# Two attention layers of an eight-layer kernel: a query-major score pass for the maxima, a key-major pass that gives the exponentials already transposed, and the values as the stationary operand in four column groups

## The chip, the core and the metric

One Trainium2 chip, of which one core is used. The metric is the device time of the whole kernel in microseconds (us), all eight layers in one launch.

## What is computed

The reference runs eight layers on x of 4 sequences by 256 tokens by 256 features, each with a layer norm ahead and a residual behind: RWKV, a mixture of experts (MOE0), Mamba, MOE0 again, attention ATTA, a top-4-of-32 mixture (MOE1), attention ATTB, MOE1 again. The change touches the two attentions. Each has 16 query heads of 16 features and 4 key/value heads, a causal mask, and a softmax over the keys; ATTB adds ALiBi slopes:

```
scores = einsum("bqgsd,bkgd->bgsqk", q, k) * scale
scores = where(causal, -inf, scores)
attn = softmax(scores, axis=-1)
ctx = einsum("bgsqk,bkgd->bqgsd", attn, v)
out = ctx @ Wo + bo
```

## The kernel before

Five queues (PE, DVE, ACT, POOL, SP) each have their own program, written out by hand; semaphores tie them together, and every queue works strictly in its written order. P is 128, a sequence is two tiles (halves) of 128 tokens, and everything of attention is fp32-accurate: queries and keys are taken apart into three bf16 parts each (take_apart, four vector operations, L404 to L407), and six products of parts are stacked along the contraction, 96 rows of Qs and Ks (102 in ATTB, where six more rows carry the ALiBi terms). The parts go through DRAM: SP writes them out (L1833, L1836) and reads them back stacked, six transfers for K (L1844) and six for Q (L1847) for each sequence. POOL does the taking apart for sequences 1 to 3, DVE for sequence 0.

The main loop runs over 64 heads (4 sequences by 16). For each head, PE computes the scores with the queries on the partitions (scores, L714 to L717: a 128x128 block, its mask as a product with the identity, a 128x256 block, its mask), DVE takes two row maxima (maxima, L1438 and L1439), ACT two exponentials with the maximum as bias (exps, L1073 and L1074), PE turns the three 128x128 fp32 blocks (turn, L725), ACT copies them to fp16 as the high part (high, L1082), DVE subtracts to get the low part (low, L1444), and PE multiplies fifteen times with the 17-column value parts (values, L743; the 17th column of ones gives the sum). Scores run two heads ahead of the turn, values two behind. After 16 heads DVE divides (context, L1456 and L1459), PE turns the context (turn_ctx, L692) and projects it (project, L697), and DVE adds it to X (L1430).

Between the heads, `between` puts the steps of the sequence two ahead into each queue (turn_x L448, keys L674, queries L686, values L681, with ACT's copies L891, L1047, L1058, L1053) and the last steps of the sequence before. Sequences 0 and 1 get these steps earlier, inside the layer ahead (`start`), all of them in bank 0. In ATTB, DVE also ends the combine of MOE1 for tiles 4 to 7 (L1608) between heads. DVE's layer norm (L1168 to L1178, with POOL's power L1643) prepares the sequence two ahead.

```
mm(p[:, 0:P], q_[:, 0:P], k_[:, 0:P], start=True, stop=False)
mm(p[:, 0:P], ident_b[:, :], mask_b[:, :], start=False, stop=True)
mm(p[:, P:3 * P], q_[:, P:T], k_, start=True, stop=False)
mm(p[:, 2 * P:3 * P], ident_b[:, :], mask_b[:, :], start=False, stop=True)
```

In a call of mm, the second argument is the stationary operand and the third the moving one. In the rows of the trace a fp32 product that is no transposition stands as two matmul instructions.

## Time and profile before

| what | value |
|---|---|
| median of 3 runs | 1029.17 us (1024.91 to 1030.07) |
| span of the profiled execution | 1022.8 us (no other time is recorded for it) |
| busy: PE / DVE / ACT / POOL | 77% / 59% / 35% / 34% of the span |
| ATTA, first score to last residual | 406.3 to 515.3 us |
| ATTB, first score to last residual | 706.8 to 824.1 us |

The span is that of one profiled execution; the busy shares are over all eight layers, and the two attention stages are some 22% of the span together.

### The profile page before, as it was taken

The numbers are of one execution on the slowest core, as the hardware profiler recorded it, in microseconds if no ns is written. First come the engines' busy times: TensorE is split into PE (matmuls) and PEld (weight loads), VectorE is DVE, ScalarE is ACT, GpSimd is POOL, SyncE is SP. The second block draws the span as 40 slices with busy tenths as digits, with TensorE's granted clock in tenths as the row PEclk, the third lists the DMA queues.
The fourth block names the chain that finished last, engine by engine and source line by source line (L and its number), as shares of the span: only waits on it lengthen the run. The fifth ranks groups of instructions, "written<-read, shape, count | busy, mean of one in ns | idle before, by whom it ended". The sixth has DMA issues, their size and how long they took to land.

```text
span 1022.8 us, 19112 instructions
## 1 busy us (share of the span) xinstructions
PE 783.3 (77%) x5662; PEld 581.2 (57%) x5663; DVE 599.9 (59%) x1729; ACT 362.1 (35%) x1090; POOL 345.2 (34%) x484
## 2 busy tenths in 40 slices
PE   4468999987769998998847999826899856988900
PEld 3455446666655444887744777514688744777600
DVE  6994565757554545878865433344878856434333
ACT  2111003542212001877622444303677622444300
POOL 4311002045410013330007555276721007555265
PEclk9775997979887977999855999956889955999955
DMA  8000000000007304433002557736333001556843
GB/s 319 1 1 1 1 1 0 1 1 1 1 1 282 88 0 80 67 56 41 23 21 56 160 163 146 135 92 134 79 48 48 23 22 49 159 164 142 136 113 103
DMA packets 60060, 75.60 MB, mean 74 GB/s; under 512 B 8528, under 2 KB 52568, under 8 KB 59364
## 3 DMA queue, kind: packets, MB, share of 16 engines
q1 hardware_dynamic: 50768, 49.46, 18.4%
q0 software_dynamic: 9216, 25.18, 12.5%
q8 instruction: 42, 0.69, 0.3%
q14 instruction: 34, 0.28, 0.1%
HBM read 50.75 MB, written 23.86 MB: 73 GB/s over the span
## 4 chain that ended last, share of the span: by engine, by line
PE 52%; DVE 22%; issue 8%; DMA 6%; ACT 5%; POOL 4%; SPq 1%; DVEq 0%; POOLq 0%; ACTq 0%
PE bank L511 11%; PE bank L851 8%; PE bank L864 5%; DMA late<-normed_x,tok 3%; PE bank L834 3%; POOL early L1758 3%; PE bank L559 2%; PE bank L596 2%; PE bank L725 2%; DMA early<-grouped_y,slot 2%; PE bank L697 2%; ACT late L1082 2%; PE bank L743 2%; DVE early L1547 2%; PE bank L686 1%
## 5 line engine op out<-in xcount | busy, mean ns | idle before, releaser
L1745 POOL DMA_INDIRECT late<-normed_x,tok x128 | 121.4, 948 | 89.0 <-PE bank L834 84.1
L1643 POOL TENSOR_TENSOR rstd<-ve,neghalf 128x2 f32<-128x2 f32 (+1 forms) x27 | 20.6, 765 | 329.7 <-DVE ve L1173 329.7
L511 PE MATMUL bank<-early,xT 128*128 128x512 f32 x256 | 118.8, 618 | 0.0
L1575 DVE TENSOR_TENSOR late<-late,bank 128x96 f32<-128x96 f32 x128 | 32.5, 254 | 137.3 <-ACT late L1132 137.3
L851 PE MATMUL bank<-arena,late 128*128 x512 | 111.3, 341 | 1.7
L891 ACT ACTIVATE xT<-bank 128x256 f32<-128x256 f32 x64 | 24.5, 390 | 213.3 <-PE bank L448 212.9
L1126 ACT ACTIVATE late<-bank 128x256 f32<-128x256 f32 x128 | 49.2, 384 | 115.4 <-PE bank L834 115.4
L851 PEld LDWEIGHTS bank<-arena,late 128*128 128x128 f32 x512 | 83.0, 196 | 9.4 <-issue 9.0
L1444 DVE TENSOR_TENSOR late<-bank,late 128x384 f16<-128x384 f32 x128 | 71.1, 555 | 26.6 <-ACT late L1082 26.3
L511 PEld LDWEIGHTS bank<-early,xT 128*128 128x128 f32 x256 | 49.4, 198 | 60.3 <-issue 52.3
L725 PE MATMUL bank<-mats,late 128*128 128x128 f32 x384 | 72.6, 303 | 11.3 <-ACT late L1074 10.9
L743 PE MATMUL bank<-vt,late 128*128 128x17 bf16 x1920 | 68.5, 172 | 14.9 <-DVE late L1459 14.3
L743 PEld LDWEIGHTS bank<-vt,late 128*128 128x128 f16 x1920 | 68.3, 98 | 18.8 <-issue 15.8
L864 PE MATMUL bank<-arena,late 96*128 x256 | 77.1, 383 | 0.1
L1758 POOL DMA_INDIRECT early<-grouped_y,slot x64 | 61.1, 955 | 45.3 <-DMA grouped_y<-late 26.8
L448 PE MATMUL bank<-mats,xn 128*128 128x128 f32 x128 | 32.2, 363 | 54.8 <-DVE xn L1178 41.2
L1082 ACT ACTIVATE late<-bank 128x384 f16<-128x384 f32 x128 | 63.8, 499 | 24.2 <-PE bank L725 23.8
L834 PE MATMUL bank<-mats,late 128*128 128x128 f32 x256 | 53.0, 289 | 23.4 <-issue 13.2
L1074 ACT ACTIVATE late<-bank,nmax 128x256 f32<-128x256 f32 x128 | 61.1, 478 | 0.0
L834 PEld LDWEIGHTS bank<-mats,late 128*128 128x128 f32 x256 | 33.8, 145 | 47.0 <-DMA late<-normed_x,tok 19.8
L1608 DVE SCALAR_TENSOR_TENSOR X<-early,wts,X 128x256 f32<-128x256 f32 x64 | 32.0, 500 | 46.4 <-DMA early<-grouped_y,slot 45.1
L1303 DVE SCALAR_TENSOR_TENSOR acc<-bank,cmb,acc 128x256 f32<-128x256 f32 x96 | 41.5, 477 | 29.1 <-PE bank L511 28.8
(239 smaller groups left out, 1687.7 us busy)
## 6 DMA issues: line engine op xcount, KB each, us to landing
grouped_y<-late SPq DMA_DIRECT2D x128, 128.0 KB
arena<-in_gu_w SPq DMA_DIRECT2D x1, 6144.0 KB, 18.5
early<-q_parts SPq DMA_DIRECT2D x48, 128.0 KB, 4.9
arena<-in_dn_w SPq DMA_DIRECT2D x1, 3072.0 KB, 32.8
q_parts<-late SPq DMA_DIRECT2D x16, 192.0 KB, 2.1
early<-in_f_w SPq DMA_DIRECT2D x1, 2048.0 KB
normed_x<-xn SPq DMA_DIRECT2D x16, 128.0 KB, 1.8
late<-normed_x,tok POOLq DMA_INDIRECT x128, 3.5
```

The costliest lines, as they stand in the source:

```text
L511: ins = mm(p[:, :], xcols(t)[:, c, :], f0_w[:, c, pair * 512:(pair + 1) * 512], start=(c == 0), stop=(c == DC - 1))
L725: ins = nc.tensor.transpose(p[:, c * P:(c + 1) * P], pexp[:, n % 3, c * P:(c + 1) * P], ident)
L743: ins = mm(bank[bk][:, lo:lo + VW], w[:, n % 3, c * P:(c + 1) * P], vt[:, seq % 3, l, h * NG + g, :], start=(k == 0), stop=(k == len(todo) ...
L834: ins = nc.tensor.transpose(bank[k][:, i * P:(i + 1) * P], xb[:, c % 4, i * P:(i + 1) * P], ident)
L851: ins = mm(bank[2 + k][:, 0:2 * FI], xbT[:, k, i, :], gu_w[:, i, bass.ds(e, 2 * FI)], start=(i == 0), stop=(i == DC - 1))
L864: mm(bank[6 + k][:, 0:D], hT[:, k, :], dn_w[:, bass.ds(e, D)], start=True, stop=True).then_inc(s["down"], 1)
L1074: nc.scalar.activation(pexp[:, n % 3, P:3 * P], p[:, P:3 * P], ACT.Exp, bias=nmax[:, n % 4, 1:2]).then_inc(as_["exp"], 1)
L1082: nc.scalar.activation(p_hi[:, n % 3, :], filled_bank(("turn", n))[:, 0:3 * P], ACT.Copy).then_inc(as_["hi"], 1)
L1126: nc.scalar.activation(xbT[:, k, :, :], bank[k][:, 0:D].rearrange("p (c n) -> p c n", c=DC), ACT.Copy).then_inc(s["xbT"], 1)
L1444: V.tensor_tensor(p_lo[:, n % 3, :], filled_bank(("turn", n))[:, 0:3 * P], p_hi[:, n % 3, :], ALU.subtract).then_inc(as_["lo"], 1)
L1745: G.indirect_dma_start(out=xb[:, j % NXB, :], out_offset=None, in_=xn_d[:], in_offset=bass.IndirectOffsetOnAxis(ap=tok[:, j:j + 1], axis=0 ...
L1758: G.indirect_dma_start(out=yg[:, i % NYG, :], out_offset=None, in_=yg_d[:], in_offset=bass.IndirectOffsetOnAxis(ap=slot[:, i:i + 1], axis= ...
```

## The change

The head loop becomes a loop over 16 groups of four heads that share a key/value head. For each group:

- peaks on PE: the scores with the queries on the partitions, as before, in three full banks of 512 columns (the mask first, as one product); only their maxima are wanted.
- maxima on DVE: three reductions over 512 columns, negated, then the maximum as two bf16 parts side by side (nm_b).
- turn_peaks on PE turns them to 8 rows, peaks_turned on ACT copies them to nmT, and two transfers of SP put them into Qs as two extra rows, against rows of ones in Ks.
- scores on PE: the same scores with the keys on the partitions and the maximum already in them, in three full banks; exps on ACT: three exponentials of 512 columns, without a bias, to fp32.
- values on PE: fp32, the values (16 columns, and 16 columns of ones) as the stationary operand, 128x32, the exponentials moving, four heads one below the other at output partitions 0, 32, 64 and 96.
- unload on ACT copies the result, turn_out on PE turns it, context on DVE divides.

The fp16 high and low parts, the fp32 turns of the exponentials and the taking apart of the values fall away. Sequences 2 and 3: POOL takes apart the keys and half of the queries, DVE the other half. The steps of `work` alternate between two banks. SP's program: both sequences 0 and 1 are written out and stacked first, then the maxima's transfers of group after group, with the stack of a later sequence put between them. The ALiBi rows are loaded in ATTB in place of ATTA. The diff, cut to its core:

```diff
-VW = HD + 1
+VW = 2 * HD
+GROUPS = B * NG
+MAXROWS = 2
...
+        nm = sb("nm", [P, 2, HALVES, NS])
+        nm_b = sb("nm_b", [P, 2, HALVES, MAXROWS * NS], BF16)
+        nmT = sb("nmT", [MAXROWS * NS, 2, T], BF16)
+        vt = sb("vt", [P, 3, HALVES * NG, VW])
...
+        P1_BANKS, P2_BANKS, WORK_BANKS = (1, 2), (3, 4), (0, 5)
+        FILLS = 3
+        NEXT = {1: (("turn_x", 0), ("turn_x", 1)), 2: (("keys", 0), ("queries", 0), ("queries", 1)), 3: (("values", 0),)}
+        START_ORDER = tuple(x for g in sorted(NEXT) for x in NEXT[g])
+        LAST = {1: (("turn_out", 1),), 2: (("turn_ctx", 0), ("turn_ctx", 1)), 3: (("project", 0), ("project", 1))}
+        TURN_EARLY = {1: (0, 1), 2: (2,), 3: (3,)}
...
+        def together(layer, tile, g, lo, hi):
+            r = "p (g i) t -> p g i t" if layer == ATTA else "p (i g) t -> p g i t"
+            return tile.rearrange(r, g=NG)[:, g, lo:hi, :]
...
+        def between(b, g, work):
+
+            if g == 3:
+                work("turn_out", b, 0)
+            for name, h in LAST.get(g, ()) if b >= 1 else ():
+                work(name, b - 1, h)
+            for name, h in NEXT.get(g, ()) if b + AHEAD_SEQ < B else ():
+                work(name, b + AHEAD_SEQ, h)
...
+                    if name == "turn_out":
+                        pe.wait_ge(as_["cu"], HALVES * seq + h + 1)
+                        p = claim(pe, bk, ("out", HALVES * seq + h), (as_["ctx"], HALVES * seq + h + 1))
+                        for k in range(HALVES):
+                            for x in range(2):
+                                lo = (2 * k + x) * P
+                                ins = nc.tensor.transpose(p[:, lo:lo + P], cu[:, x * T + k * P:x * T + (k + 1) * P], ident)
...
+                def peaks(i):
+                    b, g, n = i // NG, i % NG, r * GROUPS + i
                     seq = r * B + b
+                    if g == 0:
+                        pe.wait_ge(qk_in[seq % 2], 16 * 2 * len(SLOTS_Q) * (seq // 2 + 1))
+                        if b < 2:
+                            pe.wait_ge(w_in[f"rows{b}"], 16 if layer == ATTA else 48)
+                    q_, k_, hs_ = Qs[seq % 2], Ks[seq % 2][0:K1, g, :], heads_of(layer, g)
+                    for f in range(FILLS):
+                        bk = P1_BANKS[(FILLS * n + f) % 2]
+                        p = claim(pe, bk, ("peak", FILLS * n + f), (as_["nmax"], FILLS * n + f + 1))
+                        if f == 0:
+                            mm(p[:, :].rearrange("p (x k) -> p x k", k=P), ident_b[:, :],
+                               mask_b[:, P:T].unsqueeze(1).to_broadcast([P, NS, P]), start=True, stop=False)
+                            for x, i_ in enumerate(hs_):
+                                ins = mm(p[:, x * P:(x + 1) * P], q_[0:K1, i_, 0:P], k_[:, 0:P], start=False, stop=(x == NS - 1))
+                        else:
+                            mm(p[:, :].rearrange("p (x k) -> p x k", k=T), ident_b[:, :],
+                               mask_b[:, :].unsqueeze(1).to_broadcast([P, 2, T]), start=True, stop=False)
+                            for x, i_ in enumerate(hs_[2 * f - 2:2 * f]):
+                                ins = mm(p[:, x * T:(x + 1) * T], q_[0:K1, i_, P:T], k_, start=False, stop=(x == 1))
+                        ins.then_inc(full[bk], 1)
+
+                def turn_peaks(i):
+                    n = r * GROUPS + i
+                    pe.wait_ge(as_["nparts"], n + 1)
+                    bk = next(work_banks)
+                    p = claim(pe, bk, ("nmT", n), (as_["nmT"], n + 1))
+                    pb = p[0:MAXROWS * NS, 0:T // 2].bitcast(BF16)
+                    for h in range(HALVES):
+                        ins = nc.tensor.transpose(pb[:, h * P:(h + 1) * P], nm_b[:, n % 2, h, :], ident_b)
                     ins.then_inc(full[bk], 1)
 
+                def scores(i):
+                    b, g, n = i // NG, i % NG, r * GROUPS + i
+                    seq = r * B + b
+                    pe.wait_ge(nm_in[n % 2], 16 * MAXROWS * (n // 2 + 1))
+                    k_ = Ks[seq % 2][0:K2, g, :]
+                    for f in range(FILLS):
+                        bk = P2_BANKS[(FILLS * n + f) % 2]
+                        p = claim(pe, bk, ("score", FILLS * n + f), (as_["exp"], FILLS * n + f + 1))
+                        if f < 2:
+                            mm(p[:, :].rearrange("p (x q) -> p x q", q=T), k_[:, 0:P],
+                               together(layer, Qs[seq % 2], g, 2 * f, 2 * f + 2)[0:K2], start=True, stop=False)
+                            ins = mm(p[:, :].rearrange("p (x q) -> p x q", q=T)[:, :, 0:P], mask_b[:, P:T],
+                                     ident_b[:, :].unsqueeze(1).to_broadcast([P, 2, P]), start=False, stop=True)
+                        else:
+                            mm(p[:, :].rearrange("p (x q) -> p x q", q=P), k_[:, P:T],
+                               together(layer, Qs[seq % 2], g, 0, NS)[0:K2, :, P:T], start=True, stop=False)
+                            ins = mm(p[:, :].rearrange("p (x q) -> p x q", q=P), mask_b[:, P:T],
+                                     ident_b[:, :].unsqueeze(1).to_broadcast([P, NS, P]), start=False, stop=True)
+                        ins.then_inc(full[bk], 1)
+
+                def values(i):
+                    b, g, n = i // NG, i % NG, r * GROUPS + i
+                    seq = r * B + b
+                    bk = 6 + g // 2
+                    if g == 0:
+                        pe.wait_ge(as_["v"], seq + 1)
+                    if g % 2:
+                        free_at[bk] = None
+                    p = claim(pe, bk, ("av", n), (as_["cu"], HALVES * seq + g // 2 + 1))
+                    lo = g % 2 * T
+                    pe.wait_ge(as_["exp"], FILLS * n + 3)
+                    for j in range(NS):
+                        mm(p[j * VW:(j + 1) * VW, lo:lo + T], vt[:, seq % 3, g, :], pT0[:, n % 2, j, :], start=True, stop=False)
+                    for j in range(NS):
+                        ins = mm(p[j * VW:(j + 1) * VW, lo + P:lo + T], vt[:, seq % 3, NG + g, :], pT1[:, n % 2, j, :],
+                                 start=False, stop=True)
+                    ins.then_inc(full[bk], 1)
...
+                peaks(0)
+                peaks(1)
+                turn_peaks(0)
+                for i in range(GROUPS):
+                    if i + 2 < GROUPS:
+                        peaks(i + 2)
+                    scores(i)
+                    if i + 1 < GROUPS:
+                        turn_peaks(i + 1)
+                    if i >= 1:
+                        values(i - 1)
+                    between(i // NG, i % NG, work)
...
+                def peaks_turned(i):
+                    n = r * GROUPS + i
+                    act.wait_ge(*filled(("nmT", n)))
+                    if n >= 2:
+                        act.wait_ge(nm_in[n % 2], 16 * MAXROWS * (n // 2))
+                    nc.scalar.activation(nmT[:, n % 2, :], filled_bank(("nmT", n))[0:MAXROWS * NS, 0:T // 2].bitcast(BF16),
+                                         ACT.Copy).then_inc(as_["nmT"], 1)
+
+                def exps(i):
+                    n = r * GROUPS + i
+                    if n >= 2:
+                        act.wait_ge(*filled(("av", n - 2)))
+                    for f in range(FILLS):
+                        act.wait_ge(*filled(("score", FILLS * n + f)))
+                        to = pT1[:, n % 2, :, :] if f == 2 else pT0[:, n % 2, 2 * f:2 * f + 2, :]
+                        nc.scalar.activation(to, filled_bank(("score", FILLS * n + f))[:, :].rearrange(
+                            "p (x q) -> p x q", q=P if f == 2 else T), ACT.Exp).then_inc(as_["exp"], 1)
+
+                def unload(b, h):
+                    seq = r * B + b
+                    k = HALVES * seq + h
+                    act.wait_ge(*filled(("av", NG * seq + 2 * h + 1)))
+                    if k >= 1:
+                        act.wait_ge(*filled(("out", k - 1)))
+                    nc.scalar.activation(cu, filled_bank(("av", NG * seq + 2 * h + 1))[:, :], ACT.Copy).then_inc(as_["cu"], 1)
...
+                peaks_turned(0)
+                for i in range(GROUPS):
+                    b, g = i // NG, i % NG
+                    exps(i)
+                    if i + 1 < GROUPS:
+                        peaks_turned(i + 1)
...
+                    if g == 0 and b >= 1:
+                        unload(b - 1, 1)
+                    if g == 2:
+                        unload(b, 0)
...
+                def maxima(i):
+                    n = r * GROUPS + i
+                    if n >= 2:
+                        dve.wait_ge(as_["nparts"], n - 1)
+                    for f in range(FILLS):
+                        dve.wait_ge(*filled(("peak", FILLS * n + f)))
+                        p = filled_bank(("peak", FILLS * n + f))[:, :]
+                        if f == 0:
+                            V.tensor_reduce(nm[:, n % 2, 0, :], p.rearrange("p (x k) -> p x k", k=P), AX_X, ALU.max,
+                                            negate=True).then_inc(as_["nmax"], 1)
+                        else:
+                            V.tensor_reduce(nm[:, n % 2, 1, 2 * f - 2:2 * f], p.rearrange("p (x k) -> p x k", k=T), AX_X, ALU.max,
+                                            negate=True).then_inc(as_["nmax"], 1)
+                    dve.wait_ge(as_["nmax"], FILLS * (n + 1))
+                    if n >= 2:
+                        dve.wait_ge(*filled(("nmT", n - 2)))
+                    steps.link(V.tensor_copy(nm_b[:, n % 2, :, 0:NS], nm[:, n % 2, :, :]))
+                    V.tensor_tensor(nm_b[:, n % 2, :, NS:2 * NS], nm[:, n % 2, :, :], nm_b[:, n % 2, :, 0:NS],
+                                    ALU.subtract).then_inc(as_["nparts"], 1)
...
+                for i in range(GROUPS):
+                    b, g = i // NG, i % NG
+                    if b + AHEAD_SEQ < B and g == 1:
+                        ln_norm(layer, pair(b + AHEAD_SEQ))
+                    if i + 2 < GROUPS:
+                        maxima(i + 2)
+                    if layer == ATTB and i in COMBINE:
+                        for t in COMBINE[i]:
+                            combine(MOE1, t)
+                    between(b, g, work)
+                    if b + AHEAD_SEQ < B and g == 0:
                         ln_stats(layer, pair(b + AHEAD_SEQ))
+                    if b + AHEAD_SEQ < B and g == 3:
+                        split_queries(dve, V, steps, r * B + b + AHEAD_SEQ, 1)
...
+                    split_keys(pool, G, steps, r * B + b)
+                    split_queries(pool, G, steps, r * B + b, 0)
...
+                def peaks(i):
+                    n, g = r * GROUPS + i, i % NG
+                    seq = r * B + i // NG
+                    sp.wait_ge(as_["nmT"], n + 1)
+                    for l in range(MAXROWS):
+                        sp.dma_start(together(layer, Qs[seq % 2], g, 0, NS)[row + l:row + l + 1],
+                                     nmT[l * NS:(l + 1) * NS, n % 2, :]).then_inc(nm_in[n % 2], 16)
+
+                for b in range(AHEAD_SEQ):
+                    seq = r * B + b
+                    out_keys(seq)
+                    for c in range(DC):
+                        out_queries(seq, c)
+                    stacked(seq)
+                for i in range(GROUPS):
+                    peaks(i)
+                    b, g = i // NG, i % NG
+                    if b + AHEAD_SEQ < B and g == 3:
+                        out_keys(r * B + b + AHEAD_SEQ)
+                        out_queries(r * B + b + AHEAD_SEQ, 0)
+                    if 0 <= b - 1 < B - AHEAD_SEQ and g == 0:
+                        out_queries(r * B + b + AHEAD_SEQ - 1, 1)
+                        stacked(r * B + b + AHEAD_SEQ - 1)
```

## Rows read from the trace of the kernel before

**Rows 1.** Windows ATTA, ATTB: length, busy PE, PEld, DVE, ACT, POOL, clock, DMA, GB/s.
```profile
406.20:515.30 109.10, 97.36 (x1519) 85.78 (x1519) 84.27 (x244) 76.70 (x217) 23.16 (x45) 0.90 0.30 48
706.80:824.50 117.70, 100.23 (x1520) 87.77 (x1519) 92.42 (x261) 78.58 (x219) 33.38 (x56) 0.86 0.31 53
```

**Rows 2.** Groups by line and shape, 406 to 512: busy us, mean ns, idle before.
```profile
L1444 DVE TENSOR_TENSOR late<-bank,late 128x384 f16<-128x384 f32 x64 | 35.6, 556 | 13.2 <-ACT late L1082 13.0
...
L1082 ACT ACTIVATE late<-bank 128x384 f16<-128x384 f32 x64 | 31.9, 499 | 12.6 <-PE bank L725 12.5
L1074 ACT ACTIVATE late<-bank,nmax 128x256 f32<-128x256 f32 x64 | 30.6, 477 | 0.0
L1439 DVE TENSOR_REDUCE nmax<-bank 128x1 f32<-128x256 f32 x64 | 26.5, 414 | 0.0
L1073 ACT ACTIVATE late<-bank,nmax 128x128 f32<-128x128 f32 x64 | 23.7, 371 | 7.2 <-DVE nmax L1439 5.4
...
L1438 DVE TENSOR_REDUCE nmax<-bank 128x1 f32<-128x128 f32 x64 | 18.1, 283 | 13.0 <-PE bank L717 12.9
```

**Rows 3.** Timeline of PE, one head in the steady loop: start us, us, engine, line.
```profile
432.53 0.22 PE L714 MATMUL bank<-early 96*128 96x128 bf16 x1
...
432.65 0.27 PE L716 MATMUL bank<-early 96*128 96x256 bf16 x1
432.76 0.22 PE L717 MATMUL bank<-mask_b,ident_b 128*128 128x128 bf16 x1
432.93 0.55 PE L725 MATMUL bank<-mats,late 128*128 128x128 f32 x3
...
433.70 0.22 PE L714 MATMUL bank<-early 96*128 96x128 bf16 x1
```

**Rows 4.** Timeline of PE's weight loads in a dense fp32 stretch; line L686.
```profile
341.33 0.19 PEld L511 LDWEIGHTS bank<-early,xT 128*128 128x128 f32 x1 [0.24 <-issue]
341.76 0.19 PEld L511 LDWEIGHTS bank<-early,xT 128*128 128x128 f32 x1 [0.24 <-issue]
...
L686 PE MATMUL bank<-xT,at_q x64: 377/462/794, 371.9 to 763.7; 128*128 128x256 f32 x64
```

**Rows 5.** First scores of ATTA and ATTB, and the transfer ahead of ATTA's (chain).
```profile
398.91 7.32 DMA early<-q_parts
...
406.27 0.29 PE L714 MATMUL bank<-early 96*128 96x128 bf16 x1 [0.48 <-DMA early<-q_parts]
...
706.80 0.22 PE L714 MATMUL bank<-early 102*128 102x128 bf16 x1
```

**Rows 6.** Timeline of SP's queue: stacks of the second sequence, ATTA and ATTB.
```profile
408.48 2.67 SPq L1844 DMA_DIRECT2D early<-k_parts  x6
411.20 2.88 SPq L1847 DMA_DIRECT2D early<-q_parts  x6
...
711.56 2.88 SPq L1847 DMA_DIRECT2D early<-q_parts  x6
```

**Rows 7.** DMA issues: KB each, median us from issue to landing.
```profile
early<-q_parts SPq DMA_DIRECT2D x48, 128.0 KB, 4.9
...
early<-k_parts SPq DMA_DIRECT2D x48, 32.0 KB, 1.8
```

**Rows 8.** The end of ATTA: first division after the last head, last residual.
```profile
509.67 0.26 DVE L1456 RECIPROCAL late<-bank 128x16 f32<-128x16 f32 x1 [0.38 <-PE bank L743]
...
514.84 0.42 DVE L1430 TENSOR_TENSOR X<-bank,X 128x256 f32<-128x256 f32 x1 [0.71 <-PE bank L697]
```

**Rows 9.** POOL takes apart keys and half of the queries, first and last of 8.
```profile
424.24 0.39 POOL L404 CAST late<-late 64x256 bf16<-64x256 f32 x1 [8.25 <-ACT late L1047]
...
428.21 0.67 POOL L407 TENSOR_TENSOR late<-late 128x256 bf16<-128x256 f32 x1
```

**Rows 10.** Two stretches of 3 us that follow each other (windows, columns as in rows 1).
```profile
484.00:487.00 3.00, 1.53 (x25) 1.05 (x23) 2.79 (x9) 2.70 (x9) 0.00 (x0) 0.96 0.00 0
487.00:490.00 3.00, 1.96 (x37) 1.87 (x38) 1.84 (x6) 0.41 (x2) 0.00 (x0) 0.50 0.00 0
```

336 lines of the change are left out of this document (124 added, 212 removed).

## The prediction, as it was put on record before the changed kernel was run

> **What bounds the kernel now.** I read first the two attention stages in the windows: 109 and 117 us, 22% of the span, at a granted clock of 0.90 and 0.86, with PE busy 97 and 100 us, DVE 84 and 92, ACT 77 and 79 [rows 1]. No engine has much room. The groups by line say what these are made of: in ATTA ACT's fp16 copy 31.9 us, DVE's subtraction 35.6 us, and the short maxima and exponentials of one head each [rows 2]. Then the timeline of one steady head: its scores start at 432.53 and the next head's at 433.70, so 1.17 us a head with PE in order and without a gap, 4.7 us for four heads [rows 3]. The stage from first score to last residual is 109.0 us in ATTA (406.27 to 515.26) and 117.3 in ATTB (706.80 to 824.10, by the table above) [rows 5, 8]; ATTA's is 6.8 us for four heads, of which 2.1 are the steps of other sequences, stalls, half clock and the ends. So PE bounds the steady loop, and nothing of DMA does: heads need nothing from SP within a sequence. That is what changes.
>
> **Prices.** PE, at full clock: a bf16 product of 256 columns takes the time to the next, 0.11 us, of 128 columns half of that [rows 3], so 512 columns 0.22. An fp32 product is two instructions in the trace; the dense stretch issues one of 512 columns every 0.43 us [rows 4], so a pass takes 0.21 for 256 columns and 0.11 for 128. A product ends 0.16 us later than its own issue time (0.27 against 0.11) [rows 3]. DVE: 283 ns for 128 columns, 414 for 256, so by the slope 0.68 us for 512. ACT: 371 and 477 ns, so 0.69 for an exponential over 512, an upper bound, as the bias is gone [rows 2]. SP: 0.45 us for each transfer issued (2.67 us for six) [rows 6]. Landing: 1.8 us after issue for 32 KB, 4.9 for 128 KB, whose transfers stand behind each other [rows 7], and 7.3 for the last before ATTA [rows 5].
>
> **PE's work for a group of four heads.** Peaks: three masks 0.66, four blocks of 128 and four of 256, 0.68, so 1.34; two banks serve three fills, so the third waits for DVE's first reduction, some 0.3 more: 1.65. Scores: fills of 0.33, 0.33 and 0.44; the third waits for the first exponential, which ends 0.5+0.69 us after the start, so PE is free after 1.6. The two small turns 0.12. Values: sixteen passes, eight of 0.21 and eight of 0.11, 2.56 us if they run one after another; 0.64 if four column groups truly run side by side. No row of before has a column group, so these are the ends. I take 1.6: the two passes of one fp32 product follow each other and use the same columns, so the second waits for the first, and only the second pass of one head can lie beside the first pass of the next; that makes five slots in place of eight. Sum 5.0 us (4.0 and 5.9 at the ends), against 4.7 before. **The Trainium skill** (TensorE: Matmul & The Clock Gate, Part 3, measured speedup) gives 2.38x for three column tiles; by it the values would stand near 0.8 us and the sum near 1027, on the side of the first rival below. The same skill (TensorEngine Tiling (Array Packing), key properties) speaks against the change: a change of tiling mode drains TensorE, which with two changes a group would cost it twice the 0.16 us tail, some 5 us a layer. No row here can show either.
>
> **The new chain.** Scores of group i to scores of group i+1 now pass through ACT and SP. From the start: 0.5 until the first bank is full, three exponentials 2.07, then the turned maxima of the next group are copied, because ACT has them behind these exponentials: 0.4 (between 0.37 and 0.50 of [rows 2]); SP issues two transfers, the second 0.45 later, which lands 1.8 after that: 5.2 us. The price of a 2 KB transfer between two places of SBUF stands in no row; 1.8 is the nearest, and I keep 1.4 to 4.9. DVE needs 2.0 for the three reductions and some 0.5 for the two small ones, ACT 2.9: both are covered, and so is all they lose (ACT's copy and DVE's subtraction, 67 us busy in ATTA, no longer matter).
>
> **Period by period.** A group lasts the longer of 5.25 and of 5.0 plus PE's steps between. Those are: one turn of the result (four fp32 turns) 0.43; turn_x of two tiles 0.43; turn_ctx 0.43; keys 0.85 and queries 1.7 (12 passes of 256 columns); values projection 0.6; projections 1.7; early turns of the next layer 0.43, 0.2, 0.2. Sequence 0: 5.25+5.4+7.55+6.0 = 24.2. Sequence 1: 5.25+5.9+8.0+7.7 = 26.8. Sequence 2: 23.2. Sequence 3: 5.25+5.9+5.25+7.1 = 23.5. Together 98 us (90 with values at 0.64, 111 at 2.56).
>
> **What is moved past SP.** First, the start. PE can score with the keys on the partitions only when nmT of group 0 is in Qs, and SP sends that behind the whole stack of sequence 1. That stack ends at 414.08 in ATTA and 714.44 in ATTB [rows 6]; today the first scores stand at 406.27 and 706.80 [rows 5] and hide it. One transfer of constant rows in place of four ahead of it gives ATTA back 1 us. With 0.35 to the second issue and 1.8 to 4.9 for landing behind 128 KB transfers, first key-major scores come at 415.3 to 418.4 and 716.6 to 719.7: 9.4 to 12.5 us lost a layer, 11.0 in the middle. PE has only two groups of peaks to do meanwhile. In ATTB DVE does MOE1's combine there, at least. Second, the stacks of sequences 2 and 3: 12 issues, 5.6 us (5.55 by [rows 6]), go between the maxima of groups 4 and 5 and of 8 and 9. For group 5 the queue is free 4.6 us into group 4, 1.6 after nmT is ready, and the landing is behind the stack: 1.3 to 4.4 us lost; for group 9 only the landing counts, 0 to 2.8. Sum 1.3 to 7.2 a layer, middle 4.3. Third, SP waits for POOL's parts of the keys and half of the queries behind the maxima of groups 3 and 7. POOL needs 4.6 us for these eight operations [rows 9], beginning 5 us into group 2; it ends 2.4 us into group 3, before nmT of group 4: nothing. If POOL came later, all of it would be lost.
>
> **Ends.** From the first division to the last residual ATTA takes 5.6 us now [rows 8]; unload and the turn of the result come on top, 7 us. The steps ahead of sequences 0 and 1 use two banks in place of one, so PE no longer waits for ACT's copy between keys and queries: PE idled 0.5 us there in each of three places of four starts; with the shorter taking apart I take 3 us off in all, between 0 and 5.
>
> **Sum.** A layer: 11.0+98+4.3+7 = 120.3. Two: 240.6, against 226.3; +14.3, less 3: +11. Against the profiled execution's span of 1022.8 that is 1034; its own time is not recorded, and the median lies 6.4 above the span, so 1029.2+11 = **1040 us**. With short landings 1031, with long ones 1049.
>
> **Rivals.**
> - The column groups run fully side by side (values 0.64 us). Its place is the groups in which PE is the longer, price 7.9 us a layer less: 1025, and with short landings 1015; with a small transfer of 1.4 us, 1011. It decides for a gain once a group's values take under about 0.8 us and the transfers behind a stack land within 3 us. For it: they write to other partitions. Against: the two passes.
> - They don't run side by side at all, so the change does not do what it says: 111 in place of 98, 26 us more: 1066, up to 1075.
> - The clock. Now one stretch with PE busy 1.53 of 3 us is followed by one at 0.50 [rows 10]. With a wait of 10 us at the start and 1 us in the groups on the chain it may be half for longer; at half clock PE's 5.0 become 8 to 9 a group. If a fourth of each stage ran so, 13 us a layer: 1066 too.
> - SP's queue costs more than I count because POOL or DVE hand over the parts late: each us late is a us, four times.
>
> **Chances.** Likeliest case 0.40, full overlap 0.36, no overlap 0.11, clock or queue 0.13. A difference under 0.5% (5 us) is about what a measurement of this kernel cannot tell from none. From the first case 0.02 faster, 0.11 same, 0.27 slower; from the second 0.28, 0.06, 0.02; the others are slower. Faster 0.30, same 0.17, slower 0.53. The likeliest case's own range is 1031 to 1049. The range of 1010 to 1067 takes in the overlap cases with their bounds.
>
> **What would show it.** First key-major scores 9 to 12 us behind the first peaks, released by a DMA; PE then waiting for a DMA in most groups, steps of 5.2 us on the chain and 7 to 8 where keys or projections stand between; a longer wait at groups 5 and 9; value products 0.1 us apart on average if I am right, 0.04 if they overlap wholly, 0.16 if not at all. ACT's busy time in a stage near 50 us, DVE's near 60. I am wrong if the first scores come within 5 us of the peaks, if the small transfers land in under a microsecond, or if the groups last under 5 us.

## The result, and the profile after

The changed kernel takes **1072.84 us** (median of 4 runs, 1068.52 to 1073.91); the kernel before took 1028.57 on the same chip (4 runs). Ratio 1.0439, 95% interval [1.0402, 1.0477]: 44 us slower. The prediction was 1040, slower by 11. The profiled execution has a span of 1072.1 us, against 1022.8 before.

The two stages in the windows (columns as in [rows 1]; the first window begins near where the first scores stood before, 7 us behind this kernel's first peaks):

```profile
407.00:537.00 130.00, 93.81 (x675) 51.34 (x674) 53.16 (x139) 44.19 (x97) 13.53 (x23) 0.84 0.22 33
735.00:872.00 137.00, 95.86 (x695) 51.52 (x693) 63.89 (x162) 45.95 (x100) 21.34 (x31) 0.86 0.25 41
```

Against [rows 1], PE's busy time fell a little (97 to 94, 100 to 96), DVE's by 29 to 31 us, ACT's by 33, and each stage is more than 20 us longer. Every engine works less and the stage takes longer: the time is in waits. PE's waits in ATTA from 407 to 524, by releaser (total us, times, longest):

```profile
PE bank L757 <- DMA early<-nmT: 19.8, 5, 6.5
PE bank L732 <- DVE nm L1501: 6.2, 12, 1.2
PE bank L762 <- ACT late L1125: 4.6, 11, 0.4
```

L757 is the first key-major score product of a group, early<-nmT the small transfer that puts the maxima on Qs' rows. Nearly 20 us hang on it, and three waits carry almost all: 6.43 us at the start, 5.51 at group 5 and 6.54 at group 9. SP's queue around group 5, and PE at the start of the stage:

```profile
440.54 0.39 SPq L1919 DMA_DIRECT2D q_parts<-late  x1
441.05 2.75 SPq L1931 DMA_DIRECT2D early<-k_parts  x6
443.84 2.88 SPq L1935 DMA_DIRECT2D early<-q_parts  x6
446.77 1.22 SPq L1943 DMA_DIRECT2D early<-nmT  x2
```

The landing of the second of these transfers, from the chain of waits:

```profile
447.41 5.65 DMA early<-nmT
```

```profile
400.00 0.61 PE L727 MATMUL bank<-mask_b,ident_b 128*128 128x512 bf16 x1 [5.86 <-DMA early<-q_parts]
...
414.52 0.61 PE L757 MATMUL bank<-early 98*128 98x512 bf16 x1 [6.43 <-DMA early<-nmT]
```

The maxima of group 5 are issued from 446.77, and group 5 is scored at 453.11: the second transfer, whose issue began at 447.41, needs 5.65 us. The scores after a wait are also slow: the same product takes 0.61 us here and 0.39 in the steady loop below. The windows that follow the waits at the start (414.5), at group 5 (453) and at group 9 (488) show why (the third number from the end is the granted clock):

```profile
414.50:420.00 5.50, 5.43 (x19) 1.79 (x19) 1.38 (x2) 2.04 (x4) 0.00 (x0) 0.50 0.00 1
420.00:427.00 7.00, 6.64 (x38) 3.24 (x36) 1.66 (x5) 2.81 (x6) 0.00 (x0) 0.56 0.00 1
427.00:441.00 14.00, 11.59 (x94) 6.99 (x94) 7.45 (x18) 5.78 (x13) 5.55 (x10) 1.00 0.09 23
453.00:461.00 8.00, 6.62 (x44) 3.40 (x45) 2.04 (x5) 2.79 (x6) 0.00 (x0) 0.76 0.01 3
488.00:496.00 8.00, 6.65 (x39) 3.35 (x40) 1.87 (x5) 2.03 (x4) 0.00 (x0) 0.60 0.00 1
```

In 414.5 to 420 PE is busy 5.43 of 5.50 us at 0.50, the level of 1.2 GHz, just after an idle 6.43. By contrast the last two groups, at full clock (no peaks are left to do in them):

```profile
518.29 0.38 PE L757 MATMUL bank<-early 98*128 98x512 bf16 x1
...
519.53 0.39 PE L762 MATMUL bank<-early 98*128 98x512 bf16 x1 [0.42 <-ACT late L1125]
519.76 0.38 PE L764 MATMUL bank<-ident_b,mask_b 128*128 128x512 bf16 x1
520.07 0.22 PE L745 MATMUL bank<-ident_b,nm_b 128*8 128x128 bf16 x1
520.08 0.42 PE L780 MATMUL bank<-late,vt 128*32 128x256 f32 x3
...
520.18 0.59 PE L780 MATMUL bank<-late,vt 128*32 128x256 f32 x5
520.54 0.46 PE L782 MATMUL bank<-late,vt 128*32 128x128 f32 x8
520.92 0.66 PE L707 MATMUL bank<-mats,late 128*128 128x128 f32 x4
...
523.32 0.39 PE L757 MATMUL bank<-early 98*128 98x512 bf16 x1 [0.98 <-DMA early<-nmT]
```

From scores to scores 5.03 us, the last 0.98 of it the wait for the chain. A group that still has peaks, from 496.04, takes 5.03 us as well, and there PE does not wait for the chain at all:

```profile
500.62 0.39 PE L732 MATMUL bank<-mask_b,ident_b 128*128 128x512 bf16 x1 [0.42 <-DVE nm L1501]
501.07 0.38 PE L757 MATMUL bank<-early 98*128 98x512 bf16 x1
```

The sixteen value passes run from 520.08 to the next instruction at 520.92: **0.84 us**, where one after another they were priced at 2.56. What the stages are made of, in us:

| part | predicted, each layer | ATTA | ATTB |
|---|---|---|---|
| start: landing of the first stack to the first key-major scores | 11.0 | 14.5 | 14.4 |
| first to last key-major scores | 95.2 | 108.8 | 113.8 |
| last scores to last residual | 14.1 | 13.2 | 12.0 |
| sum | 120.3 | 136.5 | 140.2 |

The first stack lands at 399.97 in ATTA and at 730.84 in ATTB, where the first peaks follow at once; the first key-major scores stand at 414.52 and 745.25. In the kernel before the first scores followed that landing at once, at 406.27 and 706.80 [rows 5]. The second line's 95.2 is 98 + 4.3 less the last period of 7.1. Last residuals end at 536.6 and 871.0. The excess over the prediction is 36 us: 32 in the second line (13.6 and 18.6) and 7 in the start (3.5 and 3.4), less 3 in the end. Against [rows 5, 8] the stages are 27.5 and 22.9 us longer, 50.4 together. The span grows by 49.3: ATTA's first stack lands 6.3 us earlier than before, ATTB's 2.7 later behind ATTA's last residual, and 2.4 more come behind ATTB.

### The profile page after: what moved, and what is told of

It is laid out like the page before. It is cut to its first block, busy times and chain, and to the rows that moved or that the text cites. A ratio compares the mean times of both kernels' runs of the same rounds, so it can differ in the third digit from the quotient of the medians.

```text
span 1072.1 us, 15130 instructions
## 1 busy us (share of the span) xinstructions
PE 776.4 (72%) x4030; PEld 511.5 (48%) x4031; DVE 544.9 (51%) x1529; ACT 296.6 (28%) x850; POOL 326.7 (30%) x443
## 3 DMA queue, kind: packets, MB, share of 16 engines
q0 software_dynamic: 9216, 25.18, 12.2%
## 4 chain that ended last, share of the span: by engine, by line
PE 50%; DVE 18%; DMA 13%; issue 6%; SPq 5%; POOL 4%; ACT 3%; POOLq 0%; DVEq 0%; ACTq 0%
PE bank L518 10%; PE bank L892 7%; DMA late<-normed_x,tok 5%; PE bank L905 4%; DMA early<-nmT 4%; PE bank L875 3%; POOL early L1833 3%; PE bank L566 2%; SPq L1935 2%; PE bank L603 2%; DMA early<-grouped_y,slot 2%; SPq L1931 2%; ACT late L1125 2%; PE bank L712 1%; DVE early L1620 1%
## 5 line engine op out<-in xcount | busy, mean ns | idle before, releaser
L1125 ACT ACTIVATE late<-bank 128x512 f32<-128x512 f32 x96 | 54.6, 596 | 113.9 <-PE bank L759 104.0
L875 PE MATMUL bank<-mats,late 128*128 128x128 f32 x256 | 53.1, 290 | 26.5 <-issue 13.3
L1501 DVE TENSOR_REDUCE nm<-bank 128x4 f32<-128x512 f32 x32 | 22.1, 690 | 77.3 <-PE bank L730 77.1
L1653 DVE COPY late<-bank 128x256 f32<-128x256 f32 x128 | 54.3, 424 | 3.5 <-PE bank L905 1.4
L757 PE MATMUL bank<-early 98*128 98x512 bf16 (+1 forms) x64 | 27.6, 448 | 39.4 <-DMA early<-nmT 39.4
L455 PEld LDWEIGHTS bank<-mats,xn 128*128 128x128 f32 x128 | 19.7, 190 | 66.6 <-DVE xn L1237 41.0
L1504 DVE TENSOR_REDUCE nm<-bank 128x2 f32<-128x512 f32 x64 | 44.0, 687 | 5.7 <-PE bank L735 2.6
## 6 DMA issues: line engine op xcount, KB each, us to landing
arena<-in_gu_w SPq DMA_DIRECT2D x1, 6144.0 KB, 18.6
```

The source lines that it names most:

```text
L455: ins = nc.tensor.transpose(p[:, c * P:(c + 1) * P], xn[:, t, c * P:(c + 1) * P], ident)
L875: ins = nc.tensor.transpose(bank[k][:, i * P:(i + 1) * P], xb[:, c % 4, i * P:(i + 1) * P], ident)
L1125: nc.scalar.activation(to, filled_bank(("score", FILLS * n + f))[:, :].rearrange("p (x q) -> p x q", q=P if f == 2 else T), ACT.Exp).then_ ...
L1504: V.tensor_reduce(nm[:, n % 2, 1, 2 * f - 2:2 * f], p.rearrange("p (x k) -> p x k", k=T), AX_X, ALU.max, negate=True).then_inc(as_["nmax"], 1)
L1653: V.tensor_copy(yb[:, c % NXB, :], bank[6 + k][:, 0:D]).then_inc(s["yb"], 1)
```

## The experiments

All ratios are to the kernel before on the same chip; the changed kernel stands at 1.0439, and 0.001 is about 1 us. The runs were made on several chips, where the kernel before took 1019 to 1027 us, so compare ratios and not times. A "period" is the time from one group's first key-major product to the next's. In ATTA the changed kernel's are 5.7, 7.3, 7.4, 6.7, **11.5**, 7.7, 8.3, 8.4, **11.2**, 7.2, 5.0, 7.1, 5.0, 5.1, 5.0.

### The column groups

**e3_one_column**: all four heads' values use output partitions 0 to 31, and the two products of a head follow each other.

```diff
-  mm(p[j * VW:(j + 1) * VW, lo:lo + T], vt[:, seq % 3, g, :], pT0[:, n % 2, j, :], ...)
+  mm(p[0:VW, lo:lo + T], vt[:, seq % 3, g, :], pT0[:, n % 2, j, :], ...)
```


> All four heads' values go to output partitions 0 to 31, one column group, so the context of three heads of four is lost. If the groups overlap wholly in the changed kernel (sixteen passes in 0.84 us by its profile), they now take 2.6 us, and where PE is the longer path (some 9 of 16 groups a layer) that is 1.7 us each: 1095 to 1110. If the sixteen passes are the same length here, the overlap is an artefact of the modelled ends, and the time stays at 1073. My five slots would have been 1.6 us in the changed kernel, which its profile already speaks against.

1112.40 us, 1.0894 [1.0844, 1.0943]. PE's timeline in one group:

```profile
511.42 0.59 PE L780 MATMUL bank<-late,vt 128*32 128x256 f32 x2
511.85 0.38 PE L781 MATMUL bank<-late,vt 128*32 128x128 f32 x2
512.07 0.59 PE L780 MATMUL bank<-late,vt 128*32 128x256 f32 x2
```

0.65 us for the four passes of a head, 2.6 for a group, against 0.84. The overlap is real, and worth 1.8 us a group. The 46 us are more than was expected: in ATTA eleven periods grow by 1.5 to 2.7 us, not nine by 1.7.

### Who is late: the transfer's queue, its landing, or PE's order

**e1_act_issues**: ACT issues the two transfers right after it has copied the maxima, SP only the stacks.

```diff
+  act.wait_ge(as_["nmT"], n + 1)
+  for l in range(MAXROWS):
+      act.dma_start(together(layer, Qs[seq % 2], g, 0, NS)[...], nmT[...]).then_inc(nm_in[n % 2], 16)
```


> ACT, not SP, issues the two transfers of each group's maxima, right behind its copy to nmT. Theory 1 (the loss comes from SP's order: the maxima stand behind the stacks of sequences 1, 2 and 3): the first key-major scores come some 6 us earlier in each layer and the waits at groups 5 and 9 (11.5 and 11.3 us from scores to scores) fall to 6 or 7, together 25 to 33 us, 1040 to 1048. Theory 2 (the 5.5 us of landing are contention with the stack's transfers, whoever issues): the waits keep most of their length, 8 to 14 us gained, 1059 to 1065. Theory 3 (the issue does not matter, the chain does): within 5 us of 1073, as ACT has 1 us of issuing more in each group's chain.

1055.61 us, 1.035 [1.0302, 1.0398]: 9 us back. ACT's timeline before group 5, and PE's next scores:

```profile
437.23 1.20 ACTq L1120 DMA_DIRECT2D early<-nmT  x2
```

```profile
442.90 0.61 PE L757 MATMUL bank<-early 98*128 98x512 bf16 x1 [3.02 <-DMA early<-nmT]
```

The second transfer is issued at 437.85 from a queue of its own and still lands 5.0 us later, while SP's stack runs. At the start of ATTA ACT issues from 401.09, right behind its copy, and it helps as little:

```profile
402.31 5.99 DMA early<-nmT
```

The first scores come 13.7 us behind the first peaks, in place of 14.5. So the larger part is the landing beside the stack and not the place in SP's queue, as theory 2 had it.

**e2_turn_first**, **e4_scores_first**, **e7_interleave**: three orders of PE's program. In e2 PE turns and ACT copies the maxima of group i+1 ahead of the scores and exponentials of group i; in e4 PE scores group i ahead of the peaks of group i+2; in e7 the fills alternate: peaks 0 and 1, scores 0 and 1, peaks 2, scores 2.

```diff
# e2
+  if i + 1 < GROUPS: turn_peaks(i + 1)
   scores(i)
-  if i + 1 < GROUPS: turn_peaks(i + 1)
# e4
-  peaks(i + 2); scores(i)
+  scores(i); peaks(i + 2)
# e7
-  peaks(i + 2); scores(i)
+  peaks(i + 2, (0, 1)); scores(i, (0, 1)); peaks(i + 2, (2,)); scores(i, (2,))
```


> PE turns the maxima of group i+1 ahead of the scores of group i, and ACT copies them ahead of the exponentials of group i; nothing else is moved. The transfer then runs beside three exponentials. Theory of the chain (ACT's order puts 1.9 us of exponentials ahead of every transfer): the groups of 5.0 us become about 4.2 us and every wait for nmT shortens by some 2 us, together 20 to 30 us, 1043 to 1053. Theory of SP's order: only the waits at 5 and 9 matter and SP is late there anyway, so under 8 us are gained, above 1065.

1064.53 us, 1.0444 [1.0381, 1.0506]: no gain, as the second theory had it. PE then waits no more for the chain in a steady group, but its own work with the two waits of 0.42 us takes 5.28 (488.42 to 493.70 in that run), against 5.03 in the changed kernel. Chain and PE are about equally long, and the moved turn costs PE some 0.2 us, on which more below.

> PE does the key-major scores of group i ahead of the peaks of group i+2. If the peaks' waits for DVE (0.4 to 1.2 us in front of the third fill) stand in the path, the groups in which PE is the longer lose these waits: 8 to 20 us gained, 1053 to 1065. If they are only the time in which PE would wait for the maxima's transfer, nothing changes, or it is slower by up to 10 us, since PE then has nothing to do while it waits at groups 0, 5 and 9.

1102.89 us, 1.0802 [1.0749, 1.0854]: 37 us worse, where 10 at most were expected. PE's wait for nmT in ATTA rises from 19.8 to 37.3 us; the peaks had hidden it.

> Only PE's order within a group changes: first two fills of the peaks, first two fills of the scores, third of the peaks, third of the scores, so that the wait of 0.42 us ahead of each third fill is covered by the other's. If PE is the bound of most groups (moving the turn of the maxima changed no period, which says so), each of some 20 groups a layer pair gains up to 0.84 us and the periods of 5.0 fall to 4.5 or stay where the transfer's chain takes over: 8 to 20 us gained, a ratio of 1.025 to 1.036. If the chain over ACT and SP is the bound, nothing is gained, 1.04 or above.

1064.06 us, 1.036 [1.0321, 1.0398]: 8 us back, at the edge of what was expected. The waits of 0.42 us vanish; the periods of 5.0 stay, where the chain now sets them, and others fall by about 1. But the periods ahead of groups 5 and 9 grow to 12.8 in ATTA.

**e9_turn_interleave**: e2 and e7 together. **e8_three**: e1 as well.

```diff
# e9 = e2 + e7; e8 = e1 + e2 + e7
+  peaks(i + 2, (0, 1)); turn_peaks(i + 1); scores(i, (0, 1)); peaks(i + 2, (2,)); scores(i, (2,))
```


> The next group's maxima are turned first and PE's fills are interleaved, with SP still issuing. Each edit alone took 0 and 8 us off. If there are two paths of almost the same length, PE's own order with its waits of 0.84 us and the chain over ACT and SP of 5.0 us, both together must gain more than the two alone: periods of 4.3 to 4.6 us where 5.0 stood, 15 to 22 us in all, a ratio of 1.023 to 1.03. If a third path of 5 us is behind them, no more than interleaving alone, 1.036.

1059.64 us, 1.0343 [1.03, 1.0386]: in ATTA three of the four periods of 5.0 fall to 3.8 to 4.25, so both paths had to be shortened together (the fourth rises to 6.2); but the two stalls grow to 14.2 and 12.4 us, and 10 us are gained where 15 to 22 were expected.

> Three edits together: ACT issues the maxima's transfers, the turn and copy of the next group's maxima come ahead of the scores and exponentials, and the fills are interleaved. The transfer is then sent a whole group early, so neither its 1.9 us nor 5 us beside a stack should be waited for, and PE has no wait at its third fills: PE's 4.0 us a group and the steps between are left. 30 to 45 us gained on the changed kernel, a ratio of 1.00 to 1.015. If ACT's 1.2 us of issuing ahead of each group's exponentials takes the place of what is removed, 1.025 or above.

1057.95 us, 1.0327 [1.0296, 1.0359], as the rival had it. ACT's issuing (0.60 us a transfer) is a new wait, in ACT's waits:

```profile
ACT late L1134 <- issue: 14.6, 11, 1.3
```

### The stacks

**e5_no_stack**: the stacks of sequences 2 and 3 are not read.

```diff
-  stacked(r * B + b + AHEAD_SEQ - 1)
+  sp.wait_ge(k_out, ...); sp.wait_ge(q_out, ...); sp.wait_ge(as_["exp"], ...)
```


> The twelve transfers that stack the keys and queries of sequences 2 and 3 are left out (those sequences use the parts of 0 and 1, so half of the context is not the reference's); their parts are still taken apart and written out. It prices the stacks as a whole, by order in SP's queue and by contention. If they cause the waits of 11.5 and 11.2 us at groups 5 and 9, these fall to 5 to 7 us: 18 to 26 us gained, a ratio to the kernel before of 1.02 to 1.026. If the waits come from the maxima's own path, the ratio stays at 1.04.

1037.82 us, 1.0123 [1.0098, 1.0147]. First to last scores take 90.8 and 97.8 us, against 108.8 and 113.8: the two stacks seem to cost 18.0 and 16.0 us a layer, where 4.3 was predicted. Period by period ATTA's 18.0 are 6.3 and 6.2 ahead of groups 5 and 9, 1.3 and 2.0 in the groups right behind them, and 2.3 in the second period (7.3 against 5.0). The second period lies ahead of these stacks, so the stacks cost nearer to 16 us in ATTA and 15 in ATTB, which agrees with the 32 us between the ratios. PE's waits in ATTA from 413 to 505:

```profile
PE bank L732 <- DVE nm L1501: 7.1, 12, 1.2
PE bank L757 <- DMA early<-nmT: 7.1, 3, 6.4
```

Of the long waits only that at the start is left (6.4).

**e13_small_stack**: the same twelve issues with a fraction of the bytes.

```diff
+  m = NG if seq % B < 2 else 1        # keys; queries: HEADS or 2
-  sp.dma_start(Ks[seq % 2][rows, :, :], k_d[l]...)
+  sp.dma_start(Ks[seq % 2][rows, 0:m, :], k_d[l]...[:, 0:m, :])
```


> Each of the twelve transfers of the stacks of sequences 2 and 3 is still issued, at its place in SP's queue, but brings one head of four of the keys and two of sixteen of the queries; the other heads of these sequences are scored with the parts of sequences 0 and 1. So SP's work of issuing stays and the bytes go. Theory 1 (the bytes: the small transfers of the maxima land late because they share the DMA engines with the stack): they land in about 2 us after their issue at groups 5 and 9, and most of the 32 us that leaving the stacks out brought come back: ratio 1.015 to 1.025, the group before group 5 and 9 about 7 to 8 us. Theory 2 (the queue: the time is that of SP's issuing and of DVE's late half of the queries): ratio 1.03 to 1.04, the waits stay over 4 us.

1050.03 us, 1.0244 [1.0206, 1.0281], as theory 1 had it; first to last scores 98.3 and 104.8, and 7.3 us ahead of groups 5 and 9 in ATTA. So of the 34 us between the changed kernel and e5 in both stages, 19.5 go with the bytes (10.5 and 9.0, with the 2.3 of the second period in them) and 14.5 with the issuing and what SP waits for in it. The chain of waits at group 5:

```profile
438.26 0.42 SPq L1937
438.68 0.04 issue
438.73 0.61 SPq L1945
439.37 1.61 DMA early<-nmT
440.98 0.05 issue
441.03 0.39 PE bank L757
```

The same transfer, behind the same number of issues, lands in 1.61 us in place of 5.65. PE's wait there is 1.9 in place of 5.5.

**e11_spread_stack**: the six transfers of queries in two threes, behind the maxima of groups 5 and 6 (9 and 10). **e10_early_maxima**: SP sends the maxima of group 0 ahead of the stack of sequence 1, those of group 1 in its middle.

```diff
# e11
+  if 0 <= b - 1 < B - AHEAD_SEQ and g in (1, 2): stacked_queries(seq, range(3 * g - 3, 3 * g))
# e10
+  if b == 1: peaks(0)
   stacked(seq)
+  if b == 1: peaks(1)
   stacked_queries(seq)
```


> The six query transfers of the stacks of sequences 2 and 3 no longer stand in one row behind the six of the keys: three are issued behind the maxima of group 5 (9), three behind those of group 6 (10). Without any stack the ratio was 1.012, so 32 us hang on the stacks. If it is the queue of 128 KB transfers ahead of one 2 KB transfer that costs it, the waits at 5 and 9 fall from 11.4 to 7 or 8 and two smaller waits of 1 to 2 us come up at 6 and 7: 8 to 14 us gained, 1.03 to 1.036. If the price is that of the bytes, wherever they stand, or if the peaks of group 8 then wait for the queries, it stays within 4 us of 1.044.

1067.66 us, 1.0422 [1.0371, 1.0474], as the second theory had it. From 414 to 524 PE waits 1.6 us for nmT but 11.1 for the stacked queries: the price stays wherever the stack stands.

> SP sends the maxima of group 0 ahead of the stack of sequence 1, and those of group 1 between its keys and its queries. The first key-major scores come some 8 us earlier in ATTA and 10 in ATTB, since the wait of 6.4 us for a transfer that lands behind the stack goes. If that wait is simply time lost, 13 to 18 us are gained, a ratio of 1.026 to 1.031. If the later stack of sequence 1 then holds the maxima of group 2 or the peaks of group 4, half is given back, 1.035 to 1.04.

1066.66 us, 1.0388 [1.0335, 1.0442]: half is given back. The same small transfer ahead of the stack, SP's timeline and PE's:

```profile
406.42 1.38 SPq L1946 DMA_DIRECT2D early<-nmT  x2
```

```profile
408.87 0.39 PE L757 MATMUL bank<-early 98*128 98x512 bf16 x1 [0.69 <-DMA early<-nmT]
```

The first scores come 8.8 us behind the first peaks. The wait of 6.4 us at the start falls to 0.69, and the same product takes 0.39 us in place of 0.61. But periods 2 and 3 grow to 10.4 and 9.5: PE waits 4.4 us for the stack of sequence 1, which is later now.

**e15_queries_first**: DVE takes apart its half of the queries ahead of `between`.

```diff
+  if b + AHEAD_SEQ < B and g == 3: split_queries(dve, V, steps, r * B + b + AHEAD_SEQ, 1)
   between(b, g, work)
-  if b + AHEAD_SEQ < B and g == 3: split_queries(dve, V, steps, r * B + b + AHEAD_SEQ, 1)
```


> DVE takes apart its half of the queries ahead of the context and the residuals of the same group, not behind them, so that this half is written out earlier, at group 9 above all (it was 2 us late there). Theory 1 (SP waits for that half at group 9): the wait at group 9 is 1 to 2 us shorter in each layer, ratio 1.038 to 1.042. Rival (the steps it is moved ahead of, the division and the residuals, then come late instead, or PE waits for their banks): no gain, ratio 1.043 to 1.048.

1062.87 us, 1.0354 [1.0288, 1.042]. The period before group 9 falls from 11.2 to 8.9 in ATTA and from 11.5 to 9.1 in ATTB; that before group 5 does not fall in ATTA (11.6) and falls in ATTB from 11.3 to 9.7. The median gain is more than expected, its interval reaches into the expected range. In ATTA 2.3 us of the gain stand in the second period (7.3 to 5.0), which the edit does not touch.

### The half clock

**e6_warm** and **e16_warm32**: 14 and 32 thrown-away products ahead of the scores of groups 0, 5 and 9.

```diff
+  if f == 0:
+      for _ in range(32 if i in (0, 5, 9) else 0): mm(p, ident_b, mask_b...)
+      pe.wait_ge(nm_in[n % 2], ...)
```


> Fourteen bf16 products of 512 columns, which nothing reads, stand on PE ahead of the wait for the maxima of groups 0, 5 and 9 (3 to 6 us of work inside waits of 6 us). Theory of the clock (after such a wait PE runs at half clock for about one group, whose period is 7.2 to 7.7 in place of 5.3 to 6 us): 1.5 to 2 us for each of six waits, 9 to 12 us gained, a ratio of 1.032 to 1.036. Rival (those periods are long because of what DVE and the turns do): within 3 us of 1.044.

1067.30 us, 1.0406 [1.0385, 1.0428]: the 14 products ended 3.4 to 4.9 us before the scores, and in ATTA these again took 0.61 us. It settled nothing.

> 32 products whose result is thrown away ahead of the scores of groups 0, 5 and 9, in place of the 14 of an earlier run, which left a gap of 3.4 to 4.9 us; they should fill the whole wait. The wait itself stays. Theory 1 (the half clock after a wait costs 1.5 to 2.3 us a time, six times in the two layers): the group after each wait runs at full clock, and ratio is 1.030 to 1.036. Rival (the clock falls all the same, or another thing makes these groups long): within 3 us of the changed kernel, ratio 1.040 to 1.046.

1063.49 us, 1.0353 [1.032, 1.0387], as theory 1 had it. The windows that stood at 0.50 to 0.76 stand at 1.00:

```profile
414.00:420.00 6.00, 4.18 (x34) 1.74 (x37) 2.32 (x5) 2.68 (x6) 0.00 (x0) 1.00 0.00 1
420.00:427.00 7.00, 6.17 (x57) 3.33 (x50) 2.32 (x5) 3.42 (x9) 0.00 (x0) 1.00 0.01 3
```

The stalls stay (periods of 12.1 and 11.5, somewhat longer than 11.5 and 11.2, as the products run up to the scores and at the start delay them), but the groups behind them take 5.1, 5.1, 6.4 and 5.2 us in place of 5.7, 7.3, 7.7 and 7.2: 6.1 us in ATTA, and 3.4 in ATTB. So filling the waits brings some 9 us of the 44.

How long the half clock lasts behind a wait differs from one execution to another. The changed kernel's ran at 0.50 from 414.5 to 424. In e15 the first scores stand at 411.70, behind a wait of 5.9, and the clock was back some 5 us later:

```profile
414.00:417.00 3.00, 3.00 (x14) 1.23 (x13) 1.28 (x2) 0.85 (x2) 0.00 (x0) 0.50 0.00 1
417.00:420.00 3.00, 2.49 (x26) 1.02 (x24) 1.13 (x4) 1.83 (x4) 0.00 (x0) 1.00 0.00 1
```

That is the second period of 7.3 against 5.0; in e5 and e13 it is 5.0 too, without any product thrown away. So 2.3 of the 6.1 us in ATTA are not lost in every execution, and the half clock is put at 7 to 9 us of the 44.

### Together

**e12_four** (e2, e7, e10, e11), **e17_five** (e15 as well), **e18_five_warm** (e17 with e11 undone and 28 thrown-away products at groups 1, 5, 9) and **e14_all_no_stack** (e2, e5, e7, e10).

```diff
# e12 = e2 + e7 + e10 + e11; e17 = e12 + e15
# e18 = e2 + e7 + e10 + e15 + products as in e16; e14 = e2 + e7 + e10 + e5
```


> The three kernels beside it in one: turn first, interleaved fills, early first maxima, spread stack. If the account so far is whole (start about 8 us a layer, stacks 16 us a layer, PE's order some 5 us a layer against the kernel before), this should come to 0.995 to 1.01 of the kernel before, 35 to 50 us under the changed kernel. If the parts cover each other's gains, 1.015 to 1.025.

1041.17 us, 1.0146 [1.0102, 1.0191]: slower than before still. Alone e10 and e11 bring 5 and 2 us and e2 with e7 10; together they bring 30. The traces above show why the parts brought so little: each had moved a wait to another place.

> The four edits that stood at 1.0146 together (maxima turned ahead of the scores, alternating fills, maxima of groups 0 and 1 sent early, the queries' stack in two parts) and DVE's half of the queries ahead of the context. With the four edits PE still waited 15.9 us for stacked queries. Theory 1 (DVE's half holds up the stack, 2 us each time): PE's waits for the queries fall by 1 to 2 us at sequences 2 and 3, four times: ratio 1.006 to 1.012. Rival (the bytes of the stack alone set these waits): no change, ratio 1.012 to 1.018.

1034.61 us, 1.0074 [1.0047, 1.0102], in the range of theory 1, though not by its mechanism alone: PE's wait for stacked queries in ATTA did not fall (10.5 us in e17, 9.9 in e12); that for the maxima did, from 5.3 to 2.3, and first to last scores take 2.2 us less. PE's waits in ATTA:

```profile
PE bank L727 <- DMA early<-q_parts: 10.5, 3, 4.1
PE bank L732 <- DVE nm L1505: 2.3, 3, 1.4
PE bank L758 <- DMA early<-nmT: 2.3, 2, 1.5
```

> As the run before it with the queries' stack in one part again, and 28 products whose result is thrown away ahead of the scores of groups 1, 5 and 9, which fill the wait for the maxima. If the shares add up (turn and alternating fills 10 us, early maxima 5, queries first 9, full clock 9, of the 45 us that the changed kernel is slower) the ratio is 1.01 to 1.02. If the small transfers' landing beside the stack is what sets groups 5 and 9, filled or not, and its share is larger once the rest is shorter, it stays above 1.02. A ratio under 1.00 would need the landing to be hidden, which nothing here does.

1040.59 us, 1.0143 [1.0119, 1.0166]: the shares roughly add up.

> The changed kernel with the maxima turned ahead of the scores, with fills alternating, with the maxima of groups 0 and 1 sent early, and without the stacks of sequences 2 and 3, whose queries and keys are then those of sequences 0 and 1. It tells what the new loop would cost if nothing stood ahead of the maxima in SP's queue. Theory 1 (the stacks alone turn a gain into a loss): periods of 4 to 5 us where no steps stand, two stages of 78 to 90 us, ratio 0.975 to 0.995. Rival (the chain through four engines and PE's own work are as long as before even so): ratio 1.00 or more.

1016.66 us, 0.9907 [0.9881, 0.9932]. First to last scores take 87.4 and 92.9 us. The new loop would be a gain of some 10 us with its order repaired and nothing ahead of its maxima; but this kernel leaves out reads that the result needs, and with the stacks in, no version here reaches the kernel before.

## Why the prediction was wrong

The direction was right, the size was four times too small, outside the range.

- **Step that failed: "the stacks of sequences 2 and 3", 1.3 to 7.2 us a layer, 4.3 taken.** Leaving them out brought 18.0 and 16.0, some 16 and 15 of it theirs. Three things went wrong in it. The landing behind a stack was kept within 1.8 to 4.9; it was 5.4 to 5.7, and e13 shows the same transfer landing in 1.61 without the bytes. For group 9 only the landing was counted, 0 to 2.8; its period lost 6.2. DVE's half of the queries came late there, as `between` puts the context and the residuals of the sequence before ahead of it (the rows below), and e15 gave 2.3 us back. And each wait was followed by a group at half clock, 1.3 to 2.0 us.
SP's timeline ahead of group 9, which is scored at 488.82; the maxima were issued 10.7 us behind those of group 8:

```profile
471.96 1.24 SPq L1943 DMA_DIRECT2D early<-nmT  x2
476.50 0.38 SPq L1919 DMA_DIRECT2D q_parts<-late  x1
...
482.71 1.20 SPq L1943 DMA_DIRECT2D early<-nmT  x2
```

- **The clock** stood among the rivals, as a fourth of each stage at half clock, 13 us a layer. It costs 7 to 9 us in both layers together (from e16) and belongs to the stacks' and the start's waits, so it should have been a term of the sum: each of the six waits costs 1.2 to 1.6 us more behind it.
- **The period of PE**: values were taken at 1.6 us, by the argument that two passes of one product use the same columns. They take 0.84. The argument was wrong: passes of different heads overlap across both passes. The Trainium skill (TensorE: Matmul & The Clock Gate, Part 3, measured speedup) has 2.38 for three column tiles, from which the prediction estimated 0.8 us, and the trace agrees: 0.84 against 2.6 in one column is a factor of 3.1. Against this peaks and scores were priced 0.4 us too low: in the group from 496.04 they took 1.90 and 1.77, against 1.65 and 1.6.
- **The change of tiling mode**, priced at twice 0.16 us a group from the Trainium skill's rule that it drains TensorE (TensorEngine Tiling (Array Packing), key properties) and left out of the sum. The trace agrees in kind and has less: the product of 512 columns at 519.76 is followed after 0.31 us by the 128x8 turn, where the one at 519.53 is followed after 0.23 by another of 128x128; behind the last value pass some 0.1 us more than a pass go by until 520.92; between the 128x8 turn and the 128x32 passes nothing is lost. That is about 0.2 us a group. In e2 the turn stands alone between products of 128x128, with 0.31 us ahead of it again and 0.10 lost behind it, which is most of the 0.25 us by which e2's groups are longer. Whether it is a drain or a weight load that cannot run ahead, no run tells.
- **The table of periods** came out right by luck, without its parts being right: 90.8 us in ATTA without the stacks, against 98 less 7.1. Overlap made PE shorter, while the waits for the third fills (7.1 and 5.8 us in e5's ATTA) and DVE's part of the queries (periods of 8.3 and 8.4 against 8.0 and 7.7) made it longer. That these cancel is worked out from the periods, not shown by a run of its own. ATTB, 7 us longer, has MOE1's combine on DVE in it (a wait of 4.8 us for the maxima); I had named this work only as a cover for the start.
- **The chain**, 5.2 predicted, 5.0 to 5.1 measured. Right, and e9 shows that it was only one of two equal paths.
- **The start**, 11.0 a layer, 9.4 to 12.5: 14.5 and 14.4, too small in both. The landing took 5.55 and 5.04 us where 1.8 to 4.9 were kept, the second issue began 0.8 us behind the stack and not 0.35, and the stack of sequence 1 was out 8.1 us (ATTB 8.6) behind the first landing, not 6.8 (7.6): the 1 us for the constant rows of ATTA did not come.
- **POOL handing over late costs nothing**: SP's k and q writes of POOL's parts were on time (436.42 for the last one ahead of group 5). Right for POOL; it was DVE's half that was late.
- **The ends**: 14.1 predicted from the last scores on, 13.2 and 12.0. The 3 us taken off for the starts of the layers were too few in ATTA: its first stack landed 6.3 us earlier than before, and 6.2 to 12.2 earlier in the profiled executions of all the runs here, whose start is the same. In ATTB, counted from ATTA's end, it landed 2.7 later (between 1.7 earlier and 2.6 later in the others). Only one execution of the kernel before is profiled, and no run takes the two banks alone, so the cause stays open.
- **The rival of full overlap** (1025, or 1015) had its mechanism right and its result wrong: one of its conditions was that the transfers behind a stack land within 3 us, and they don't. Nor would that have been enough: in e13 the transfer at group 5 lands in 1.61 us and the values overlap, and the kernel is still slower than the one before by a ratio of 1.0244.

Still open: how the 14.5 us that remain with the small stacks divide between SP's issuing (5.6 us a stack) and the waits for POOL and DVE in it, and why the transfers beside the stack take 5 us even from another engine's queue (shared DMA engines are the likely reason; no run took them apart). e17 with thrown-away products as well was not tried.
